# A recommendation tower: the order of comparisons, roundings and subtractions ahead of the first tile

## The diff under test

VectorE's first subtraction moves ahead of its first four comparisons, and its second from behind the last four comparisons to ahead of them. ScalarE's third rounding moves from ahead of field 9's copy to ahead of field 7's.

```diff
-ROUNDED_BEFORE = (1, 9)
+ROUNDED_BEFORE = (1, 7)
...
             dve.wait_ge(rows_ready, 1)
+            subtract_part(0)
             choose(0, 0, CHUNKS // 2)
-            subtract_part(0)
+            subtract_part(1)
             choose(0, CHUNKS // 2)
-            subtract_part(1)
```

## What the kernel has to compute

```python
# 26 tables of 32 columns, 1024 samples
e = stack([tbl_f[ids[:, f]] for f in range(26)], axis=1)          # (1024, 26, 32)
x1 = einsum('bik,bjk,hij->bhk', e, e, W1) + b1[None, :, None]      # 128 rows h
x2 = einsum('bik,bjk,hij->bhk', x1, e, W2) + b2[None, :, None]
z = sum(concatenate([x1, x2], axis=1), axis=-1)                    # (1024, 256)
h = concatenate([z, dense_ctx], axis=1)
h = maximum(h @ W_top1 + b_top1, 0.0)
h = maximum(h @ W_top2 + b_top2, 0.0)
y = h @ W_top3
```

## Baseline

| what | value |
| --- | --- |
| time, median of 3 runs | 257.16 us (257.13 to 258.13) |
| the profiled execution's own time | 257.37 us |
| its span in the profile | 255.3 us |
| PE busy | 231.0 us, 90% |
| DVE busy | 176.3 us, 69% |
| ACT busy | 158.0 us, 62% |
| POOL busy | 161.5 us, 63% |
| start of the first products (L910) | 41.66 us |
| start of the last gather (L460) | 213.53 us |

### Its profile

The page is one execution under the profiler, slowest core; times in us unless marked ns, Lnnn a source line. Parts: engine busy times, 40 slices in busy tenths (PEclk is TensorE's granted clock), DMA queues, the critical chain, the costliest instruction groups (busy, mean ns, idle before and its releaser), DMA issues.

```text
span 255.3 us, 5969 instructions
## 1 busy us (share of the span) xinstructions
PE 231.0 (90%) x2246; PEld 218.6 (86%) x2246; DVE 176.3 (69%) x410; ACT 158.0 (62%) x280; POOL 161.5 (63%) x167
## 2 busy tenths in 40 slices
PE   0859914996999999999999999999999999999995
PEld 0437604995999999999999999999999999999994
DVE  4692999999994199819981998299829972990101
ACT  5467888677866486648664866486638663866301
POOL 2778777788777777777777777777777774000000
PEclk9979985899999999999999999999999999999999
DMA  6971110134303421342134213421342032102110
GB/s 250 364 281 13 17 11 12 15 77 131 60 12 81 111 46 15 76 112 45 13 80 110 43 14 78 110 44 13 77 110 44 13 79 47 28 4 66 41 26 1
DMA packets 16463, 17.68 MB, mean 69 GB/s; under 512 B 4344, under 2 KB 13800, under 8 KB 16320
## 3 DMA queue, kind: packets, MB, share of 16 engines
q1 hardware_dynamic: 10674, 13.44, 19.1%
q0 software_dynamic: 5120, 2.63, 7.6%
q10 hardware_dynamic: 654, 1.42, 1.5%
HBM read 11.50 MB, written 0.70 MB: 48 GB/s over the span
## 4 chain that ended last, share of the span: by engine, by line
PE 61%; DVE 3%; issue 1%; DVEq 0%
PE ring L910 28%; PE z_ps L924 14%; PE h_ps L984 5%; PE h_ps L957 5%; PE h_ps L950 3%; PE z_ps L931 2%; DVE pairs L579 1%; PE z_ps L939 1%; PE ring L957 1%; PE z_ps L950 1%; PE h_ps L961 1%; PE z_ps L941 1%; DVE bd L574 1%; DVE xe L554 0%; DVE own L558 0%
## 5 line engine op out<-in xcount | busy, mean ns | idle before, releaser
L460 POOL DMA_INDIRECT emb<-in_tbl,ids_now x160 | 160.7, 1005 | 52.2 <-issue 48.2
L910 PE MATMUL ring<-bd,pairs 128*91 128x108 f32 (+1 forms) x1024 | 100.2, 260 | 8.7 <-DVE bd L574 8.5
L910 PEld LDWEIGHTS ring<-bd,pairs 128*91 128x91 f32 (+1 forms) x1024 | 98.0, 169 | 10.0 <-issue 9.6
L741 ACT ACTIVATE prod<-ring 91x432 f32<-91x432 f32 (+1 forms) x128 | 67.4, 529 | 24.8 <-PE ring L910 24.5
L741 ACT ACTIVATE bd<-xe 32x416 f32<-32x416 f32 x48 | 46.7, 973 | 25.7 <-DVE xe L554 25.3
L579 DVE TENSOR_TENSOR pairs<-own,xe 128x896 f32<-128x896 f32 (+1 forms) x64 | 54.7, 913 | 0.6 <-PE ring L910 0.2
L924 PEld LDWEIGHTS z_ps<-prod,vt 128*128 128x128 f32 x416 | 47.6, 192 | 1.4 <-ACT vt L741 1.1
L924 PE MATMUL z_ps<-prod,vt 128*128 128x128 f32 x416 | 47.8, 276 | 0.9 <-ACT vt L741 0.9
L501 DVE TENSOR_SCALAR chosen<-ids_across,row_of 125x768 bf16<-125x768 int32 x64 | 39.5, 685 | 2.6 <-DMA ids_across<-in_picked_ids 2.1
L511 DVE TENSOR_REDUCE emb<-h_ps 128x160 f32<-128x480 f32 x8 | 5.2, 656 | 43.3 <-PE z_ps L950 34.6
L1068 PE MATMUL ring<-w1s,w2t 128*128 128x365 f32 x52 | 21.0, 562 | 10.2 <-DVE w1s L533 7.5
(11 more groups left out here) (64 smaller groups left out, 155.9 us busy)
## 6 DMA issues: line engine op xcount, KB each, us to landing
ids_across<-in_picked_ids SPq DMA_DIRECT2D x8, 384.0 KB
emb<-in_tbl,ids_now POOLq DMA_INDIRECT x160
extra_sb<-prod SPq DMA_DIRECT2D x24, 78.0 KB
prod<-prod SPq DMA_DIRECT2D x8, 175.5 KB
w2t<-in_L_rec_W SPq DMA_DIRECT2D x1, 1216.0 KB, 10.7
prod<-prod SPq DMA_DIRECT2D x8, 143.0 KB
wt_sb<-in_W_top SPq DMA_DIRECT2D x2, 512.0 KB, 12.9
prod<-in_small_tables ACTq DMA_DIRECT2D x1, 768.0 KB, 6.4
```

Source lines behind the costliest of these rows:

```text
L460: pool.indirect_dma_start(out=emb[par][:, K * f:K * f + K], out_offset=None, in_=tables[f][:, :], in_offset=bass.IndirectOffsetOnAxis(ap=i ...
L741: return nc.scalar.activation(dst, src, ACT.Copy)
L910: mm = pe.matmul(tile_bank(t, m)[0:ROWS[x], u * NJ * NG:(u + 1) * NJ * NG], pairs[:, s, ROW0[x]:ROW0[x] + ROWS[x]], bd[par][:, s].rearrang ...
```

## Timing with the edit

Faster: a run takes 0.6% less time than it did.

The changed kernel takes 255.47 us (median of 20 runs, 254.48 to 256.69); the kernel before, run beside it, takes 257.21 us (255.38 to 258.26). The ratio is 0.994 with a 95% interval of 0.9921 to 0.996: faster by 1.7 us, where 4.2 us were forecast. The profiled execution took 255.45 us with a span of 253.4 us, 1.9 us less than before.

A forecast was written before the change was run, and what follows sets the result against it. Up to TensorE's first products the engines' turns and VectorE's work set the pace, then TensorE, full to the end. 257.16 less 4.2 us for the earlier start gave 253.0 us, between 252.2 and 255.0.

The forecast's parts named there:

- The chain ahead of the picks: Before the first tile: second rounding ends at 12.5 us, third at 16.7, TensorE reaches the picks near 18.3 instead of 22.5.
- The term of 4.2 us: After 2.2 us of picks, VectorE starts on the first tile near 20.5 us, 4.2 us earlier.
- The third rounding's place: Third rounding, now ahead of the seventh field, runs 15.1 to 16.7 us; TensorE, four banks ahead, loses some 0.3 us.
- Gathers don't move: Last gather stays issued at 213.53 us, needed near 216.5; little to spare, could take back part; sum subtracts only 4.2 us.
- The start of the products moves by the same 4.2 us, and TensorE is full from there: VectorE and ScalarE's last V copies move forward, so TensorE's first products start 4.2 us earlier; then TensorE is full throughout.
- The way to a slower kernel: Late subtraction holds ScalarE ahead of the seventh field; TensorE idles, low clock, about 258.5 us; 0.03 for slower by over 0.5%.

## Looking back

### Why the prediction was right about the start and wrong about the sum

The main cause of the measured 1.7 us: VectorE's earlier subtractions bring the picks of the first tile (TensorE's matmuls that fetch six of the 26 fields) 3.9 us forward, and then gathers (GpSimd's transfers of the other fields' rows) that had still had room, and that the change also makes later, take 1.3 to 1.7 us of it back. With the last four gathers of every tile left out, the new order is 3.4 us faster than the old one with the same gathers left out (253.83 against 257.19 us); with all gathers it is 1.7 us faster. Part of either figure goes with TensorE's clock: among the runs with a mean granted clock of 0.978 to 0.980, few as they are, the medians differ by 1.8 us without those gathers (255.63 in two runs, 253.83 in four) and by 0.5 us with them (255.73 in six runs, 255.23 in twelve). The gathers take back 1.3 us in that count and 1.7 us in the other.

- *The chain ahead of the picks* was read rightly. The prediction had the second rounding end at 12.5 us (it ended at 12.58), the third run from 15.1 to 16.7 (15.21 to 16.74), and TensorE reach the picks at 18.3 (18.54) without idling or losing its clock. Its matmuls of V formed one piece, and between 16 and 18 us the granted clock was 1.00 instead of 0.50. The term of 4.2 us measured 3.9, and 0.18 us of that are not the change's: TensorE's first matmul starts at 7.34 us instead of 7.52, with the landing of the ids. (The prediction speaks of twelve fields ahead of the picks; the rows have 26 matmuls, two a field, so 13, and its sum goes by 13.) In the three other profiles with the early subtractions the picks start at 18.58, 18.80 and 19.22 us. They follow ScalarE's first rounding, which waits for the small tables' load and starts at 7.64, 7.83 and 8.30 us there and at 7.62 here. In the last two TensorE does stand ahead of the picks, for 0.24 us with the gathers left out and for 1.10 and 0.24 us with the 256 KB load moved.
- *The third rounding's place*, the second half of the change, was counted as part of the chain and is worth nothing that shows: with it put back, the picks start at 18.58 us, and the time is 255.86 us, with an interval that holds that of the changed kernel.
- *"Gathers don't move"* is the step that failed, in two ways. The prediction did say that a gather could take back part, but of the last one alone, and its sum put this at nothing. First, the prediction looked at the last gather, issued at 213.53 us, and gave it until 216.5. Its data belong to the second set of the last tile, which VectorE transposes only at 220.72 us, 6 us after the issue ended (the first set's transpose is the one at 216.39), so it had room. The ones to look at were the 20th and the 40th, the last of tiles 0 and 1, which VectorE reaches before TensorE's full stretch. VectorE would now have been at them at 34.5 and 64.6 us; they were there at 35.1 and 66.5. Second, gathers do move. By an estimate from the 1.4 to 1.5 us that data took from the end of the issue, where VectorE stood waiting and no load ran beside them, the two had landed near 33.3 and 64.5 us in the kernel before, 5.1 and 3.3 us ahead of their use, and would just have been in time for the new order. But the 20th was issued at 32.67 us instead of 30.85, mostly because the subtraction had moved onto GpSimd's fourth gather: that took 2.49 us instead of 0.95. And the 40th, though issued 0.7 us earlier than before, now ran beside SyncE's 256 KB load, which had moved forward with the rest, and landed 4.0 us after its issue ended. With that load moved behind the next tile's moves of products the gather landed after 1.4 us, and the wait fell from 1.87 to 0.48 us.
- *"The start of the products moves by the same 4.2 us, and TensorE is full from there"* failed with that: the first products moved by 3.05 us, 0.64 us of the loss being the wait for the 20th gather. TensorE is not full from there either; it waits for VectorE's last additions to V at 58.60 us (1.35 us; before, 1.69 us at 61.77), so that VectorE's waits still count, and at tile 1 it got a gap of 1.18 us that left 1.83 us.
- *The way to a slower kernel*, ScalarE standing ahead of the copy of field 7 for a late subtraction, did not come: the second subtraction ended at 15.17 us and the rounding began at 15.21, while TensorE worked on.

The rows of the last tile in the kernel before, VectorE's transposes of its two sets:

```profile
216.39 0.92 DVE L554 STREAM_TRANSPOSE xe<-emb 128x416 f32<-128x416 f32 x1
...
220.72 0.91 DVE L554 STREAM_TRANSPOSE xe<-emb 128x416 f32<-128x416 f32 x1
```

That the fourth gather waited for the subtraction is read from the traces and was not tried by itself. How the two meet differs by a few tenths of a microsecond from profile to profile, and the wait at tile 0 with it. With the 256 KB load moved, the subtraction happened to start later, at 9.93 us, the fourth gather took 0.94 us and the fifth 1.81, the 20th was issued at 31.70 us, and VectorE did not wait for it. With the third rounding put back, the fourth took 2.35 us, the 20th was issued at 32.71, and VectorE waited 0.56 us. The rows agree closely: GpSimd's gather ends 0.82 us after VectorE's subtraction in each of three pairs. The two stretched gathers of the changed kernel (ends 11.83 and 15.99 us; the subtractions end at 11.01 and 15.17):

```profile
9.34 2.49 POOL L460 DMA_INDIRECT emb<-in_tbl,ids_now  x1 [0.30 <-issue]
...
14.63 1.36 POOL L460 DMA_INDIRECT emb<-in_tbl,ids_now  x1 [0.30 <-issue]
```

and one of the kernel before (ends 14.64; its first subtraction ended at 13.82):

```profile
13.28 1.36 POOL L460 DMA_INDIRECT emb<-in_tbl,ids_now  x1 [0.30 <-issue]
```

The Trainium skill says in "SBUF — State Buffer", section "SBUF: two separate sides", that of a VectorE operation with two inputs in SBUF and a GpSimd operation that reads SBUF the one that starts first holds the ports that they share for its whole length, and the other is blocked. The trace agrees where GpSimd comes second: the subtraction has both inputs in SBUF and stretches gathers, the comparisons (one input tensor) at 10.93 us leave theirs at 0.94 us, and so do the pair products, whose one input lies in PSUM. Where the gather came first it does not: with the load moved, a gather ran from 9.44 to 10.38 us, and the subtraction that started beside it at 9.93 us took 1.76 us as ever. Nor is a gather stretched that starts together with the subtraction (0.94 us at 12.03 us in the kernel before); the next one is.

### What to carry to other kernels

When a chain ahead of the steady stretch is shortened, list every transfer that the following tiles wait for, with the time at which it lands and the time at which it will be wanted; the smallest room of them can cap the gain, and here it was found at the first tiles, not at the last. Then ask whether the change moves those landings too. A transfer without any wait in the profile of before can be the next limit: here 3.9 us were freed, the 20th and the 40th gather had some 5.1 and 3.3 us of room by an estimate, and the change itself made the one 1.8 us and the other 2.0 us later than that estimate. Moving an engine also moves what its progress triggers: a load that had come behind the gathers came beside them, and a VectorE operation fell on another GpSimd instruction.

### What the hardware showed that was not expected

- A 256 KB load issued 0.2 us ahead of a gather made its data late by 2.6 us (4.0 us from the end of the issue to VectorE's start on it, against 1.4 us without the load). Issued 0.56 us ahead, in the profile with the third rounding put back, it came to 3.1 us.
- Leaving TensorE idle for a moment can cost more than the idle time. In the profile with the load moved, TensorE got further ahead and then stood for 2.11 us ahead of V's last transposes at 58.24 us; its granted clock fell to 0.50 until about 65 us, and the 52 interaction matmuls took 8.10 us, not 6.07. In the changed kernel's profile the same wait was 1.35 us and the clock stayed at 1.00. The two rows, of the profile with the load moved:

```profile
58.24 2.48 PE L1023 MATMUL ring<-ident,v 128*128 128x128 f32 x13 [2.11 <-ACT v L741]
61.35 8.10 PE L924 MATMUL z_ps<-prod,vt 128*128 128x128 f32 x52 [0.64 <-ACT vt L741]
```

- Of the twenty runs of the changed kernel, twelve had a mean granted clock of 0.978 to 0.980 and took 254.48 to 255.66 us; seven had 0.965 or 0.966 and took 256.0 to 256.69. The one that is left had 0.973 and took 256.18 us. None of the seven was profiled, so where they lost their clock is not shown.
- The kernel before has such groups too. Of 29 runs of it beside the experiments, seventeen had 0.972 or 0.973 (median 257.18 us), as its profile has, with the clock at 0.50 ahead of the picks; six had 0.978 to 0.980 (median 255.73 us, 255.24 to 256.76) and six 0.966 or 0.967 (258.16 to 260.26 us). None of the six with the higher clock was profiled. If they are those that kept the clock ahead of the picks, which is not shown, a large part of the measured 1.7 us is that clock, for at that level the changed kernel is only 0.5 us faster.
- The granted clock of the rows reads 1.00 from the start, but the first matmuls of the kernel before, from 7.5 to 10.7 us, took about 815 ns each, as long as those from 15.9 us on, where the row reads 0.50; those of the same form from 11.9 us on took 471. So over the first stretch the row doesn't tell the clock, and the durations do.
